# Attention over sorted edges: order of TensorE's work in a step, and which engine writes the bfloat16 parts

## The chip, the cores and the metric

One core of one Trainium2 chip runs the kernel. The metric is the device time of one execution in microseconds; the times shown are medians of several runs, and the profile is of one execution, taken by the hardware profiler. TensorE (PE) does matrix products, VectorE (DVE) and ScalarE (ACT) work element by element, GpSimd (POOL) issues the gathers, SyncE (SP) issues DMAs and counts landings.

## The reference

Four layers over 3125 nodes of 256 features and 50000 edges sorted by destination. The third, two rounds of graph attention (8 heads of 32), is where nearly all of the change lies:

```python
h = (x @ W).reshape(N, HEADS, HEAD_DIM)
alpha_s = jnp.einsum('nhc,hc->nh', h, a_src)
alpha_d = jnp.einsum('nhc,hc->nh', h, a_dst)
e = alpha_s[src] + alpha_d[dst]
e = jnp.where(e > 0, e, NEG_SLOPE * e)
m = jax.ops.segment_max(e, dst, num_segments=N)
ex = jnp.exp(e - m[dst])
denom = jax.ops.segment_sum(ex, dst, num_segments=N)
alpha = ex / (denom[dst] + 1e-16)
msg = h[src] * alpha[:, :, None]
out = jax.ops.segment_sum(msg, dst, num_segments=N)
```

Before it stand a relational convolution and a mixture of 16 experts, behind it a mixture of 4 experts; their work is not changed.

## The kernel before

**Tiling.** The edges stand in 196 blocks of 256, each block two halves of 128 (one edge for each partition). Nodes stand in 25 tiles of 128. A step is one block against one node tile, 221 steps in all (SU); eight steps make a chunk (CH = 8), and 28 chunks (NCH) make a layer of attention. There are two such layers, `pool_gat(0)`, `act_gat(0)` and so on, and then the same with 1.

**Gathers.** GpSimd issues two indirect DMAs for each block (L1416), which bring the rows of projected sources into a ring of 25 blocks; SyncE counts landings (L781). A block's place is free again when VectorE has weighed the steps that used it (semaphore `w_ok`).

**A chunk's way** goes through three iterations of one loop, the loop `for i in range(-2, NCH)` that all of `act_gat`, `pe_gat` and `dve_gat` run, with q = i + 2 the newest chunk, n = i + 1 the middle one, c = i the oldest:

- q: ScalarE copies the source scores of the eight steps out of the gathered rows (L1452, `scores`); TensorE turns them (L1483); VectorE runs a running maximum over sorted edges (L1618, `ends`); TensorE turns the result back (L1502, `maxima`); VectorE masks it (L1622) and splits it into three bfloat16 parts whose sum is the float32 value (`thirds`, L1551 to L1559: cast, subtract, cast, subtract, cast); 16 small products (L1511) bring the maxima to their nodes; VectorE adds the parts up and updates the table of running maxima (L1641 to L1659, `values`).
- n: VectorE computes the new table of each node's maximum behind the leaky slope (L1578, L1574, `tables`), split into three parts in the same way; 16 small products (L1494, `expand`) spread the table to the edges; VectorE computes the exponents (L1668 to L1684, `weights_of`); ScalarE takes the exponential (L1472); VectorE weighs the gathered rows (L1694, `weigh`, one instruction for each of the eight steps); TensorE sums the weighed rows by destination, steps 0 to 3 (L1523, L1524, `products`). A factor for sums that go on from the chunk before is computed and applied (L1469, L1708).
- c: TensorE's `products` of steps 4 to 7; VectorE adds all eight results to the accumulator (L1606, `adds`).

**Order.** Every engine takes its own instructions in program order. TensorE in an iteration: `scores(q)`, `products(c, 4, 8)`, `expand(n)`, `maxima(q)`, `products(n, 0, 4)`. ScalarE: `scores(q)`, the factor's exponential, `widen(n)` (L1460, a cast of the one-hot matrices to float32), the exponential of n, then three DMA issues for chunk n + 2 (L1424, L1428, L1432). VectorE: `tables(n)` alternating with `adds(c, 0, 4)` and `across(q)`; the scan of `ends(q)`; `weights_of(n)` alternating with the rest of `ends(q)`; then `weigh(n)` alternating with `adds(c, 4, 8)` and `values(q)`. `weave` takes one instruction of each sequence in turn. A `wait_ge` stops all that stands behind it on that engine. The step of `adds` on step j frees the result bank that `products` of step j + 4 needs.

Of the kernel before, what the change touches and what calls it, by code (L numbers as in the profile page):

```python
# [65 lines left out]
def weave(*chains):  # L66
    for _ in turns_of(*chains):
        pass

# [16 lines left out]
def build(nc, a, out):  # L86
    with ExitStack() as ctx:
# [353 lines left out]
        def dve_rows(i):  # L441
# [19 lines left out]
        s_in, s_rec, s_back, s_se, s_io, s_hi, s_mm, s_pos, s_raw, s_wd, s_end = (sem("sort_" + n) for n in (  # L461
            "in", "rec", "back", "se", "io", "hist", "mm", "pos", "raw", "used", "end"))
# [11 lines left out]
        def pool_sort():  # L474
# [15 lines left out]
            pool.memset(flagf[:, 1:2], 0.0).then_inc(s_end, 1)  # L490
            pool.wait_ge(s_end, 1)
# [415 lines left out]
        ix_ok, id_ok, fr_ok, ec_ok, er_ok = (sem(n) for n in ("ix_ok", "id_ok", "fr_ok", "ec_ok", "er_ok"))  # L907
# [76 lines left out]
        def dve_routing():  # L984
# [46 lines left out]
            vec.wait_ge(id_ok, 1)  # L1031
# [26 lines left out]
        def pe_routing():  # L1058
# [23 lines left out]
            mm.then_inc(id_ok, 1)  # L1082
# [261 lines left out]
        d_rep, d_ot, d_ht = sems("d_rep", 2), sems("d_ot", 2), sems("d_ht", 4)  # L1344
        have, more, more2, gone = *(act.alloc_register(n) for n in ("have", "more", "more2")), pool.alloc_register("gone")
# [7 lines left out]
        d_ob = sems("d_ob", 2)  # L1353

# [85 lines left out]
        def act_gat(L):  # L1440
            def scores(c):
                k = L * NCH + c
# [3 lines left out]
                act.reg_alu(more2, more, ET * (L + 1), ALU.add)  # L1446
                act.wait_ge(ld_ok, more2)
# [14 lines left out]
            for i in range(-2, NCH):  # L1462
                n, q = i + 1, i + 2
                if 0 <= q < NCH:
                    scores(q)
                if 0 <= n < NCH:
                    if n:
                        act.wait_ge(f_in, L * (NCH - 1) + n)
                        act.activation(fc, fc, ACT.Exp).then_inc(f_ok, 1)  # L1469
                    widen(n)  # L1470
                    act.wait_ge(x_in, L * NCH + n + 1)
                    act.activation(EX[n % 2], EE, ACT.Exp).then_inc(x_ok, 1)  # L1472
                    if n + 2 < NCH:
                        ends_and_places(act, L, n + 2)

        def pe_gat(L):
# [88 lines left out]
        def dve_gat(L):  # L1565
# [10 lines left out]
            def tables(c):  # L1576
# [4 lines left out]
                v = leaky(ln_, ln_, v)  # L1581
                yield
                if c:
# [3 lines left out]
                    yield  # L1587
                    vec.wait_ge(dv.sem, f)
                    vec.tensor_tensor(fc, lo_, ln_[:, 0:8], ALU.subtract).then_inc(f_in, 1)
                    vec.wait_ge(spread_ok, L * NCH + c)  # L1590

                def place(t):
                    o = TB[:, bass.ds(tb_.at(c * CH), 48 * CH)].rearrange("p (n c) -> p n c", c=48)
                    return o[:, :, 8 + 16 * t:16 + 16 * t]
# [793 lines left out]
```

## Time and profile before

| | |
|---|---|
| runs | 2678.91 us median of 3 (2675.39 to 2684.45) |
| the profiled execution | 2683.0 us, of which the span of the trace is 2681.2 us |
| busy in the span | PE 1931.7 us (72%), DVE 1566.8 (58%), POOL 1391.1 (52%), ACT 922.5 (34%) |
| first layer of attention | about 1303 us to 1861 us from the start of the span |
| second layer of attention | about 1906 us to 2466 us |

Times in rows are microseconds from the start of the span. A row of the timeline has start, length, engine, line, operation, operands by name and shape, a count, and in brackets the idle time of the engine before it with what ended it. Matrix products of float32 show two records each, and their ends are modelled, so lengths overlap the next start.

### The profile page before, as it was taken

What the parts mean: (1) busy time and instruction counts of PE and PEld (TensorE: products, weight loads), DVE (VectorE), ACT (ScalarE), POOL (GpSimd) and SP (SyncE); (2) the same over time, 40 slices, a digit from 0 to 9 for tenths busy, and PEclk for the clock granted to TensorE, in tenths of its full rate; (3) what the DMA queues carried; (4) which work ended last, traced back from release to release, by engine and by line L of the source; (5) the groups of instructions that cost most, each with busy time, mean ns of one, the idle gap of its engine ahead of it and who ended that gap; (6) DMA issues with size and microseconds to landing.
All of it is one profiled execution on the core that took longest, in us unless ns stands there. A gap on an engine that the chain in (4) does not pass through costs nothing.

```text
span 2681.2 us, 37834 instructions
## 1 busy us (share of the span) xinstructions
PE 1931.7 (72%) x10306; PEld 1539.3 (57%) x10306; DVE 1566.8 (58%) x5038; ACT 922.5 (34%) x2028; POOL 1391.1 (52%) x1415
## 2 busy tenths in 40 slices
PE   7999765666676699996366676665466666665799
PEld 5888644444345699996245554454344554554477
DVE  5200134344336655556378788788468787788744
ACT  4344599995001344443221111111311111112522
POOL 1100277777770234442477777770477777771233
PEclk9999878777765799998777888887778888787789
DMA  5544577775333799996455555550455555550000
GB/s 212 202 188 192 200 242 239 244 236 186 104 104 99 255 356 351 351 345 228 147 158 174 162 172 175 160 174 20 144 159 174 160 173 168 165 175 23 1 24 25
DMA packets 207423, 473.88 MB, mean 177 GB/s; under 512 B 33230, under 2 KB 100370, under 8 KB 200750
## 3 DMA queue, kind: packets, MB, share of 16 engines
q0 software_dynamic: 63520, 179.35, 23.3%
q1 hardware_dynamic: 112878, 190.07, 19.8%
q10 hardware_dynamic: 30816, 101.99, 10.7%
q8 instruction: 92, 1.51, 0.2%
q14 instruction: 117, 0.96, 0.1%
HBM read 367.19 MB, written 104.90 MB: 176 GB/s over the span
## 4 chain that ended last, share of the span: by engine, by line
PE 39%; POOL 26%; DVE 14%; issue 14%; DMA 4%; DVEq 2%; ACT 1%; POOLq 0%; SPq 0%; ACTq 0%
POOL arena L1416 13%; POOL arena L774 12%; PE banks L421 10%; PE banks L1209 9%; PE banks L1221 3%; PE banks L1523 3%; PE banks L1524 3%; DMA arena<-ht,srcT 2%; DVE arena L1694 2%; DVE arena L1606 2%; DMA arena<-tr,idx1T 1%; PE banks L1375 1%; DVE arena L1659 1%; PE banks L1494 1%; PE banks L2113 1%
## 5 line engine op out<-in xcount | busy, mean ns | idle before, releaser
L1416 POOL DMA_INDIRECT arena<-ht,srcT x784 | 777.1, 991 | 310.3 <-issue 232.8
L774 POOL DMA_INDIRECT arena<-tr,idx1T x392 | 374.9, 956 | 327.1 <-DMA tr<-arena 207.9
L802 PE MATMUL banks<-arena 128*128 x884 | 319.9, 517 | 186.0 <-SPq L781 169.9
L1523 PE MATMUL banks<-arena,XT 128*128 128x264 f32 x884 | 367.3, 506 | 113.3 <-DVE arena L1694 72.5
L802 PEld LDWEIGHTS banks<-arena 128*128 128x128 f32 x884 | 211.7, 257 | 294.0 <-issue 261.0
L1524 PE MATMUL banks<-arena,XT 128*128 128x264 f32 x884 | 338.9, 472 | 0.0
L1694 DVE TENSOR_TENSOR arena<-arena,nrmT 128x528 f32<-128x528 f32 x448 | 313.4, 702 | 20.3 <-ACT nrmT L1472 19.9
L1523 PEld LDWEIGHTS banks<-arena,XT 128*128 128x128 f32 x884 | 208.2, 249 | 178.8 <-DVE arena L1694 83.2
L421 PE MATMUL banks<-parts 128*128 128x512 f32 x1200 | 274.9, 391 | 4.7 <-DVE parts L381 4.7
L825 DVE TENSOR_TENSOR X<-X,banks 128x256 f32 x221 | 92.2, 417 | 312.4 <-PE banks L802 311.5
L421 PEld LDWEIGHTS banks<-parts 128*128 128x128 f32 x1200 | 225.9, 189 | 52.2 <-issue 5.3
L1524 PEld LDWEIGHTS banks<-arena,XT 128*128 128x128 f32 x884 | 217.0, 245 | 53.5
L1209 PE MATMUL banks<-arena 128*128 128x128 f32 x2080 | 245.2, 276 | 0.0
L1209 PEld LDWEIGHTS banks<-arena 128*128 128x128 f32 x2080 | 239.9, 193 | 0.0
L1452 ACT COPY xn<-arena 128x16 f32 x448 | 54.4, 202 | 465.0 <-SPq L781 458.1
L1606 DVE TENSOR_TENSOR arena<-arena,banks 128x264 f32 x442 | 188.7, 427 | 10.7 <-issue 0.8
L433 ACT COPY arena<-banks 128x512 f32<-128x512 f32 x200 | 116.8, 587 | 160.0 <-PE banks L421 155.0
L1098 POOL DMA_INDIRECT ys<-arena x65 | 64.9, 998 | 188.5 <-DVE arena L1277 188.5
L816 DVE TENSOR_SCALAR arena<-iorow,dlT,nrmT 128x128 f32<-128x128 f32 x442 | 138.5, 365 | 31.8 <-PE banks L421 31.8
L1483 PE MATMUL banks<-ident,xn 128*64 128x128 f32 x112 | 24.9, 307 | 177.4 <-ACT xn L1452 177.4
L750 ACT ACTIVATE arena<-iorow,dlT 128x128 bf16<-128x128 f32 x448 | 133.8, 386 | 11.3 <-ACT arena L741 11.3
L1511 PE MATMUL banks<-arena 128*128 128x25 bf16 x896 | 31.7, 177 | 128.9 <-issue 124.7
(364 smaller groups left out, 3099.6 us busy)
## 6 DMA issues: line engine op xcount, KB each, us to landing
arena<-in_L_ffn_w_dram SPq DMA_DIRECT2D x195, 512.0 KB, 5.9
tr<-arena SPq DMA_DIRECT2D x50, 1024.0 KB, 3.9
XT<-otd ACTq DMA_DIRECT2D x52, 512.0 KB, 3.9
arena<-ohd ACTq DMA_DIRECT2D x52, 512.0 KB, 5.8
arena<-dld ACTq DMA_DIRECT2D x28, 512.0 KB, 4.9
otd<-arena ACTq DMA_DIRECT2D x28, 512.0 KB, 4.8
ohd<-arena ACTq DMA_DIRECT2D x28, 512.0 KB, 3.1
arena<-ht,srcT POOLq DMA_INDIRECT x784
```

What stands on the lines that cost most here:

```text
L421: mm = ten.matmul(B[b][:, :], x[c][:, k, :], w[:, k, 2 * j:2 * j + 2, :].rearrange("p r d -> p (r d)"), start=(n == 0), stop=(n == 5))
L433: act.copy(stage[:, i % 2, j * 512:(j + 1) * 512], B[j % 6][:, :]).then_inc(ev_ok, 1)
L750: v = ac.put(act.activation(OHs[b][:, j * P:(j + 1) * P], iorow[:, :], ACT.Abs, scale=-1.0, bias=dlT[:, q:q + 1]))
L774: pool.indirect_dma_start(Gr[:, o:o + D], None, TR, bass.IndirectOffsetOnAxis(ap=idx1T[:, q:q + 1], axis=0)).then_inc(d_g[b % NG], 16)
L802: mm = ten.matmul(B[n][:, 0:D], OHr[:, n, h, :], Gr[:, h * D:][:, bass.ds(o, D)], start=(h == 0), stop=(h == 1))
L816: vec.tensor_scalar(OHr[:, n, h, :], iorow[:, :], dlT[:, q:q + 1], nrmT[:, q:q + 1], ALU.is_equal, ALU.mult).then_inc(oh_r, 1)
L1209: mm = ten.matmul(B[bank][:, h * P:(h + 1) * P], W[b][:, k, h * P:(h + 1) * P], xTt[c][:, k, :], start=(k == 0), stop=(k == 1))
L1416: pool.indirect_dma_start(Gall[:, o:o + ROW], None, HT[L], bass.IndirectOffsetOnAxis(ap=srcT[:, q:q + 1], axis=0)).then_inc(d_g[b % NG], 16)
L1523: ten.matmul(B[n][:, 0:MSG], OH[b][:, 2 * j, :], WG[:, j, 0, :], start=True, stop=False)
L1524: mm = ten.matmul(B[n][:, 0:MSG], OH[b][:, 2 * j + 1, :], WG[:, j, 1, :], start=False, stop=True)
L1606: ins = vec.tensor_tensor(o, o, B[j % 4][:, 0:MSG], ALU.add)
L1694: vec.tensor_tensor(WG[:, j].rearrange("p a (h c) -> p a h c", c=HW), gm, ex.to_broadcast([P, 2, 8, HW]), ALU.mult).then_inc(w_ok, 1)
```

## The change

- On TensorE, `expand(n)` moves from behind `products(c, 4, 8)` to the head of the iteration, ahead of `scores(q)`.
- The three bfloat16 parts of the table and of the scan's result are written by ScalarE copies (`parts_of_tables`, `parts_of_ends`); VectorE keeps the two subtractions of each. Each part waits for the engine before (`left_ok`, `part_ok`). ScalarE's order becomes: register loads for q, `parts_of_tables(n)`, the factor's exponential, `scores(q)`, `parts_of_ends(q)`, the exponential of n, the three DMA issues, `widen(q)`.
- On VectorE the first four `adds` start four turns later, behind the table's first instructions, and two turns of `ends` are empty.
- The mask column of the maxima moves from column 8 to 24, so that the three parts stand side by side, and one reduction over them takes the place of a copy and two additions in `values`.
- In the last chunk, `weigh` leaves out the three steps that don't exist (221 of 224).
- Three semaphores are merged with others (`s_end`, `id_ok`); no instruction goes with them.

```diff
         def act_gat(L):
-            def scores(c):
-                k = L * NCH + c
+            def offsets(c):
                 ga_.load(c * CH)
...
+            def parts_of_tables(c):
+                k = L * NCH + c
+                left, part = 5 * k + 2, 4 * k + 2
...
+                act.wait_ge(left_ok, left + 1)
+                act.copy(to[:, :, 8:16], heads_of(ln_)).then_inc(part_ok, 1)
+                act.wait_ge(left_ok, left + 2)
+                act.copy(to[:, :, 24:32], heads_of(tmid)).then_inc(part_ok, 1)
+                act.wait_ge(left_ok, left + 3)
+                act.copy(to[:, :, 40:48], heads_of(tmid)).then_inc(sp_ok, 1)
+
+            def parts_of_ends(c):
...
+                act.wait_ge(sm_ok, k + 1)
+                act.copy(SB[:, :, 0:8], SM).then_inc(part_ok, 1)
+                act.wait_ge(left_ok, 5 * k + 1)
+                act.copy(SB[:, :, 8:16], SM).then_inc(part_ok, 1)
+                act.wait_ge(left_ok, 5 * k + 2)
+                act.copy(SB[:, :, 16:24], SM).then_inc(sb_ok, 1)
...
                 if 0 <= q < NCH:
-                    scores(q)
+                    offsets(q)
                 if 0 <= n < NCH:
+                    parts_of_tables(n)
                     if n:
                         act.wait_ge(f_in, L * (NCH - 1) + n)
                         act.activation(fc, fc, ACT.Exp).then_inc(f_ok, 1)
-                    widen(n)
+                if 0 <= q < NCH:
+                    scores(q)
+                    parts_of_ends(q)
+                if 0 <= n < NCH:
                     act.wait_ge(x_in, L * NCH + n + 1)
                     act.activation(EX[n % 2], EE, ACT.Exp).then_inc(x_ok, 1)
                     if n + 2 < NCH:
                         ends_and_places(act, L, n + 2)
+                if 0 <= q < NCH:
+                    widen(q)
 
         def pe_gat(L):
...
+                if n_on:
+                    to_.load(n * CH)
+                    expand(n).then_inc(spread_ok, 1)
                 if q_on:
                     scores(q)
-                if n_on:
-                    to_.load(n * CH)
                 if c_on:
                     products(c, 4, 8).then_inc(pr_ok, 1)
-                if n_on:
-                    expand(n).then_inc(spread_ok, 1)
                 if q_on:
                     maxima(q)
...
             def tables(c):
...
-                v = leaky(ln_, ln_, v)
+                vec.wait_ge(dv.sem, v)
+                vec.scalar_tensor_tensor(ln_, ln_, 0.2, ln_, ALU.mult, ALU.max).then_inc(left_ok, 1)
...
+                vec.wait_ge(part_ok, 4 * k + 3)
+                vec.tensor_tensor(heads_of(tmid), heads_of(ln_), o[:, :, 8:16], ALU.subtract).then_inc(left_ok, 1)
...
+                vec.wait_ge(part_ok, 4 * k + 4)
+                vec.tensor_tensor(heads_of(tmid), heads_of(tmid), o[:, :, 24:32], ALU.subtract).then_inc(left_ok, 1)
...
             def ends(c):
...
-                yield from thirds(lambda t: SB[:, :, (0, 9, 17)[t]:(8, 17, 25)[t]], SM, SM, sb_ok, 0)
+                yield
+                vec.wait_ge(part_ok, 4 * k + 1)
+                vec.tensor_tensor(SM, SM, SB[:, :, 0:8], ALU.subtract).then_inc(left_ok, 1)
+                yield
+                yield
+                vec.wait_ge(part_ok, 4 * k + 2)
+                vec.tensor_tensor(SM, SM, SB[:, :, 8:16], ALU.subtract).then_inc(left_ok, 1)
+                yield
...
             def values(c):
...
-                u = dv.put(vec.tensor_copy(VV, pm[:, :, 17:25]))
+                u = dv.put(vec.tensor_reduce(VV, pm[:, :, 0:24].rearrange("p s (t h) -> p s h t", h=8), AX, ALU.add))
                 yield
-                for t in (9, 0):
-                    vec.wait_ge(dv.sem, u)
-                    u = dv.put(vec.tensor_tensor(VV, VV, pm[:, :, t:t + 8], ALU.add))
-                    yield
...
             def weigh(c):
...
-                for j in range(CH):
+                for j in range(steps_of(c)):
...
-                weave(tables(n) if n_on else none(), chain(adds(c, 0, 4) if c_on else none(), across(q) if q_on else none()))
+                weave(tables(n) if n_on else none(), chain(across(q) if q_on else none(), pause(4), adds(c, 0, 4) if c_on else none()))
```

## Rows read from the trace of the kernel before

**Rows 1.** Windows, both layers: us, busy of PE, PEld, DVE, ACT, POOL, granted clock, DMA.
```profile
1303.00:1861.00 558.00, 348.90 (x1892) 263.71 (x1892) 423.99 (x1591) 92.72 (x308) 387.75 (x392) 0.79 0.51 155
1906.00:2466.00 560.00, 349.97 (x1892) 264.29 (x1892) 431.64 (x1597) 92.04 (x308) 389.35 (x392) 0.79 0.51 154
```

**Rows 2.** Groups by line, first layer: busy us, mean ns of one, idle before and releasers.
```profile
L1416 POOL DMA_INDIRECT arena<-ht,srcT x392 | 387.7, 989 | 171.0 <-issue 116.4 <-DMA ht<-arena 51.9 <-SPq L781 1.5
```

**Rows 3.** The gathers' line, both layers: ns min/median/max, first and last start.
```profile
L1416 POOL DMA_INDIRECT arena<-ht,srcT x784: 949/953/1558, 1303.1 to 2413.9; - x196
```

**Rows 4.** Waits of the first layer: us in total, times, longest.
```profile
ACT xn L1452 <- SPq L781: 236.5, 27, 24.4
...
DVE xn L1668 <- PE banks L1494: 74.0, 28, 6.2
```

**Rows 5.** Timeline of ScalarE: the first and the last of the layer's 28 exponentials.
```profile
1350.09 0.31 ACT L1472 ACTIVATE nrmT<-xn 128x128 f32<-128x128 f32 x1 [3.43 <-DVE xn L1684]
...
1850.82 0.31 ACT L1472 ACTIVATE nrmT<-xn 128x128 f32<-128x128 f32 x1 [4.16 <-DVE xn L1684]
```

**Rows 6.** Timeline of one iteration behind the last gather, and the start of the next.
```profile
1824.54 0.22 DVE L1578 TENSOR_TENSOR arena<-arena 128x64 f32 x1
...
1825.34 0.68 PE L1523 MATMUL banks<-arena,XT 128*128 128x264 f32 x2 [1.64 <-DVE arena L1606]
...
1828.97 1.53 PE L1494 MATMUL banks<-arena,XT 128*128 x16
...
1830.43 0.34 PE L1502 MATMUL banks<-ident,xn 64*128 64x64 f32 x2
1830.54 0.29 DVE L1668 TENSOR_TENSOR xn<-banks,xn 128x128 f32<-128x128 f32 x1 [1.88 <-PE banks L1494]
1830.80 0.29 DVE L1622 TENSOR_TENSOR xn<-banks,laT 128x128 f32<-128x128 f32 x1
...
1833.13 0.23 DVE L1684 TENSOR_SCALAR xn<-xn 128x128 f32<-128x128 f32 x1
...
1833.39 0.31 ACT L1472 ACTIVATE nrmT<-xn 128x128 f32<-128x128 f32 x1 [4.37 <-DVE xn L1684]
1834.04 0.71 DVE L1694 TENSOR_TENSOR arena<-arena,nrmT 128x528 f32<-128x528 f32 x1 [0.34 <-ACT nrmT L1472]
...
1842.18 0.22 DVE L1578 TENSOR_TENSOR arena<-arena 128x64 f32 x1
```

**Rows 7.** Groups by line and shape, whole span: a ScalarE operation, a VectorE reduction.
```profile
L939 ACT ACTIVATE arena<-arena 128x64 f32<-128x64 f32 x1 | 0.3, 256 | 0.0
...
L933 DVE TENSOR_REDUCE arena<-arena 128x10 f32<-128x160 f32 x1 | 0.3, 322 | 0.4 <-ACT arena L939 0.4
```

**Rows 8.** Timeline of the last layer: VectorE waiting for ScalarE.
```profile
2542.78 0.69 ACT L2129 ACTIVATE parts<-banks,arena 128x512 fp32r<-128x512 f32 x1 [0.71 <-PE banks L2115]
...
2543.50 0.75 DVE L2146 TENSOR_SCALAR srcT<-banks,arena 128x512 f32<-128x512 f32 x1 [0.65 <-ACT parts L2129]
```

**Rows 9.** Timeline of TensorE: first chunk's spreads, and products behind a stop.
```profile
1344.48 2.26 PE L1494 MATMUL banks<-arena,XT 128*128 x16 [0.24 <-issue]
...
1770.09 0.41 PE L1483 MATMUL banks<-ident,xn 128*64 128x128 f32 x2 [3.85 <-ACT xn L1452]
1770.84 1.04 PE L1523 MATMUL banks<-arena,XT 128*128 128x264 f32 x2 [0.34 <-DVE arena L1606]
...
1776.16 0.56 PE L1494 MATMUL banks<-arena,XT 128*128 x16
```

**Rows 10.** Timeline of VectorE: the last chunk's additions.
```profile
1858.12 2.71 DVE L1606 TENSOR_TENSOR arena<-arena,banks 128x264 f32 x5 [0.25 <-PE banks L1524]
```

**Rows 11.** Timeline: a gather beside a VectorE cast, and the layer's last gather.
```profile
1795.61 0.95 POOL L1416 DMA_INDIRECT arena<-ht,srcT  x1 [0.30 <-issue]
1796.11 0.24 DVE L1555 CAST arena<-xn 128x128 bf16<-128x128 f32 x1
...
1809.05 0.95 POOL L1416 DMA_INDIRECT arena<-ht,srcT  x1 [0.30 <-issue]
```

More of the change, by code:

```diff
@@ L68, in weave, with pause @@
         pass
+def pause(n):
+    for _ in range(n):
+        yield
 def none():
@@ L460, in build @@
         recv = {k: (H if k == "nrm" else H.bitcast(I32))[0:RW, 0:4 * RL].rearrange("p (j k) -> p j k", k=4) for k in names}
-        s_in, s_rec, s_back, s_se, s_io, s_hi, s_mm, s_pos, s_raw, s_wd, s_end = (sem("sort_" + n) for n in (
-            "in", "rec", "back", "se", "io", "hist", "mm", "pos", "raw", "used", "end"))
+        s_in, s_rec, s_back, s_se, s_io, s_hi, s_mm, s_pos, s_raw, s_wd = (sem("sort_" + n) for n in (
+            "in", "rec", "back", "se", "io", "hist", "mm", "pos", "raw", "used"))
         def unsorted(eng, body):
@@ L906, in build @@
         d_gp = sem("d_gp")
-        ix_ok, id_ok, fr_ok, ec_ok, er_ok = (sem(n) for n in ("ix_ok", "id_ok", "fr_ok", "ec_ok", "er_ok"))
+        ix_ok, fr_ok, ec_ok, er_ok = (sem(n) for n in ("ix_ok", "fr_ok", "ec_ok", "er_ok"))
         d_cb, d_c2 = sems("d_cb", 2), sem("d_c2")
@@ L1446, in scores @@
                 act.reg_alu(more2, more, ET * (L + 1), ALU.add)
+            def parts_of_tables(c):
+                k = L * NCH + c
+                left, part = 5 * k + 2, 4 * k + 2
+                act.load([into], doff[48][0:1, c * CH:c * CH + 1])
+                o = act.snap(into, min_val=0, max_val=(NS - 1) * 48)
+                to = TB[:, bass.ds(o, 48 * CH)].rearrange("p (n c) -> p n c", c=48)
+                if c:
+                    act.wait_ge(spread_ok, k)
+                act.wait_ge(left_ok, left + 1)
[5 more added lines that the diff above has]
+            def parts_of_ends(c):
+                k = L * NCH + c
+                if c:
+                    act.wait_ge(mx_ok, k)
+                act.wait_ge(sm_ok, k + 1)
[4 more added lines that the diff above has]
+                act.copy(SB[:, :, 16:24], SM).then_inc(sb_ok, 1)
+            def scores(c):
+                k = L * NCH + c
                 act.wait_ge(ld_ok, more2)
@@ L1587, in tables @@
                     yield
+                k = L * NCH + c
+                o = TB[:, bass.ds(tb_.at(c * CH), 48 * CH)].rearrange("p (n c) -> p n c", c=48)
+                vec.wait_ge(part_ok, 4 * k + 3)
+                vec.tensor_tensor(heads_of(tmid), heads_of(ln_), o[:, :, 8:16], ALU.subtract).then_inc(left_ok, 1)
+                yield
+                if c:
                     vec.wait_ge(dv.sem, f)
                     vec.tensor_tensor(fc, lo_, ln_[:, 0:8], ALU.subtract).then_inc(f_in, 1)
[L1590 to L1594, printed above, removed]
[L1596 removed]
+                    yield
+                o = TB[:, bass.ds(tb_.at(c * CH), 48 * CH)].rearrange("p (n c) -> p n c", c=48)
+                vec.wait_ge(part_ok, 4 * k + 4)
+                vec.tensor_tensor(heads_of(tmid), heads_of(tmid), o[:, :, 24:32], ALU.subtract).then_inc(left_ok, 1)
+                yield
             def adds(c, j0, j1):
```

22 lines of the change are left out of this document (13 added, 9 removed).

## The prediction, made before the changed kernel ran

> **What bounds the kernel now.** I read the windows of the two attention layers first: VectorE is busy for about 76% of them, TensorE for 62%, GpSimd for 70%, and the granted clock of TensorE averages 0.79 [rows 1]. No engine is full, so the question is which chain sets the length of a chunk. The groups by line say that GpSimd's 392 gathers of a layer take 387.7 us and 116.4 us of issue between them, with hardly any wait for others [rows 2]. They run from 1303.1 to 1809.05 us, which is 507 us [rows 3, 11]. A chunk of eight steps out of 221 therefore gets its data every 18.3 us. The waits show ScalarE waiting for landed data in 27 chunks, 236.5 us, and VectorE waiting for the spreads in all 28, 74.0 us or 2.6 us each [rows 4]. The exponentials, one for each chunk, come every (1850.82 - 1350.09) / 27 = 18.55 us [rows 5]. So two things stand close together: the pace of the gathers and the engines' own chain.
>
> That chain can be read by itself in an iteration that starts behind the last gather [rows 6]. Counted from the table's first addition (1824.54) it runs: products of the old chunk at 0.80, spreads at 4.43, back-turn at 5.89, first addition of the weights at 6.00 after 1.88 us of waiting, mask at 6.26, clamp at 8.59, exponential at 8.85, first weighing at 9.50, next table at 17.64. The chain alone takes 17.6 us, and late data makes 18.55 of it on average.
>
> **The change part by part.** I build the same iteration in the new order, again from the table's first addition.
>
> *The parts of the table.* Before, VectorE wrote them in one run. Now addition, slope, copy, subtraction, copy, subtraction, copy cross between the engines five times. The four VectorE operations take 0.22 each [rows 6], the three ScalarE copies 0.26, as a ScalarE operation of the same shape [rows 7]. A crossing to ScalarE takes 0.03 (clamp to exponential) [rows 6], one back also 0.03 [rows 8]; 0.34 was seen as well, but there VectorE also loads registers [rows 6]. I take 0.03, as the nearest row without such a load, and keep 0.34 as upper bound. With 0.03 between the slope's operations this makes 0.88 + 0.78 + 0.18 = 1.85; with the upper bound 2.5. The first `adds` fill the gaps and cost nothing.
>
> The Trainium skill (VectorE: DVE Perf Modes, The TRN2 errata) gives ScalarE 224 fixed cycles of 1.2 GHz for an SBUF source and VectorE 58 of 0.96 GHz. An estimate from it puts a copy of 128 columns 0.10 us higher on ScalarE, where this trace has 0.31 against 0.24 [rows 6, 11]. By the page the three copies of the table would add 0.03 us each, some 5 us to the whole sum.
>
> *Spreads first.* The 16 small products took 1.46 us (1828.97 to 1830.43) [rows 6] and 2.2 us in the first chunk, which came out of a long stop [rows 9]. I take 1.46, as the work in front of them in the queue is short in both, and keep 2.2 as bound: end at 3.3.
>
> *Scores behind them.* ScalarE's copies of scores now stand behind the three parts and the factor's exponential; they are ready at about 3.0, hidden by the spreads. TensorE turns them in 0.41 [rows 9]: 3.7.
>
> *Products of the old chunk.* This is the crux. In TensorE's order they stand behind `scores(q)`, so they start at 3.7, not at 0.80. The four steps took 3.63 us at 2.4 GHz (1825.34 to 1828.97) [rows 6]. After a stop of 3.85 us they took 5.32 (1770.84 to 1776.16), the first records at twice the length, which is the 1.2 GHz level [rows 9]. Before, the stop in front of them was 1.64 us [rows 6]. Now it grows by the later start of 1.85 - 0.80 and by the 0.41 of score turns that filled it, to 3.1, and what follows it first is only the thin spreads. So I take 5.32: end at 9.05 (7.35 at the full clock).
>
> *What VectorE does meanwhile.* It has run the scan and the first addition of the weights by about 4.8. The next instruction in its order is the mask, which waits for the back-turn, and that stands behind the products. So the wait for the spreads is gone, and a longer one appears at the mask: from 4.8 to 9.4, with weights and everything behind them queued. Products to mask is 0.37 [rows 6].
>
> *Mask to exponential.* Before, first weight addition to exponential took 2.85 [rows 6]. The first addition (0.26) is now in front, the three casts (about 0.05 of slot each behind the dependent operations) go to ScalarE, beside VectorE's other weights: 2.5, exponential at 11.9. To the first weighing 0.65 as before: 12.6.
>
> *Weighing to the next table.* Before 8.14 (9.50 to 17.64) [rows 6]. A copy and two additions go, about 0.13 of issue each; a reduction of 192 elements comes, about 0.3 by one of 160 at 0.32 [rows 7]; two turns fewer leave about 0.25 less of single maxima at the end. I take 7.8: next table at 20.4.
>
> *Moved without cost.* `widen(q)` (ScalarE) now follows the exponential and the three DMA issues; 7.8 us of weighing cover it, and the DMAs stay where they were behind the exponential, nearly two chunks ahead of their use. If that cover went, the cast would delay the next table's parts. The three weighings left out in the last chunk save nothing: VectorE there waits 0.25 us for the products anyway [rows 10]. Bounds 0 and 2 us for a layer. The semaphores merged add no instruction.
>
> *The sum.* A chunk goes from 18.55 to 20.4, 1.85 us more, in 27 intervals: 50 us a layer. The first exponential comes about 1.5 us earlier, since the first spreads (2.2 us) no longer stand in front of its back-turn. In the last iteration there is no mask: from table to exponential 3.3 + 2.85 = 6.2 where 8.64 stood (1842.18 to 1850.82) [rows 5, 6], 2.5 less. That leaves 46 us a layer, 92 in all: 2683.0 + 92 = 2775 against the profiled execution. That one is 4 us over the median of the runs, so I say 2771. GpSimd will wait for room in its ring instead of setting the pace.
>
> **The rivals.**
>
> *Full clock.* If the spreads keep TensorE at 2.4 GHz, a chunk takes 18.7: 0.15 x 27 - 4 is nothing, and with some data still late 18.9 to 19.2, so 2679 to 2697. For it speaks that the stop of 1.64 us left the clock up; against it the longer stop.
>
> *Spreads at 1.2 GHz too.* With 2.2 us for them a chunk takes 21.1 and the run (2.55 x 27 - 4) x 2 = 130 us more, 2809.
>
> *Faster: VectorE's relief decides.* If the mask's wait were hidden, a chunk would lose the 1.88 us wait, about 0.8 of casts, 0.4 in the weighing: 14.5. Then the gathers alone set the pace, and only the 51 us behind the last gather (1810 to 1861) shrink, by 2.6 chunks of 3 us, 16 us in both layers: 2663. The point from which it decides is the products: they would have to be done by about 4.8 us, which needs them to start before 1.2. TensorE's order speaks against it; the 74 us of waits [rows 4] and VectorE's 76% speak for it.
>
> *Faster: gathers freed.* Suppose VectorE's casts hold up GpSimd while it writes descriptors. Mean over median is 36 ns in 784 gathers, 28 us if all of it went: 2651, and only if the gathers set the pace. A gather beside a cast took 0.95, the median [rows 3, 11], so it has little. That lockout is what the Trainium skill describes (DMA: Bandwidth & Descriptors, SWDGE vs HWDGE vs iDMA) for VectorE's two-port mode; the pair of rows doesn't show it.
>
> *No change.* The gathers hold the pace and the longer chain fits under it: 2679. It needs a chunk below 18.3.
>
> **How the numbers follow.** Forecast 0.55; spreads slow too 0.10; full clock 0.15, half of it within 0.3%; no change 0.05; relief 0.13; gathers 0.02. About 0.3% is what a measurement of this kernel can tell from no change. So slower 0.72, same 0.13, faster 0.15. The likeliest case alone, with the bounds of crossings, reaches from 2740 to 2810. The range from 2676 to 2820 takes in the full clock, no change and the slow spreads, and leaves out the faster cases and the far end of the slow ones.
>
> **What would show it.** Exponentials every 20 to 21 us. VectorE's wait on the spreads gone, a wait of 3 to 5 us at the mask on the back-turn in each chunk, and about 1 us at the scan. Products of steps 4 to 7 starting 3.5 to 4 us behind the table's first addition, their first records at twice the length. GpSimd waiting for the weighing for tens of us a layer. ScalarE hardly waiting for landed data. I am wrong if the mask doesn't wait, if exponentials come every 18.3 us or faster, or if the products start before the scores.

## The result, and the profile after

The changed kernel takes 2867.6 us (median of 8 runs, 2865.63 to 2869.3) against 2681.83 us for the kernel before in the same runs: a ratio of 1.0694 (95% interval 1.0681 to 1.0706), 186 us slower. I had said 2771, with a range that ended at 2820. The direction and the place were as forecast; the size was twice the forecast. The profiled execution has a span of 2864.6 us, 183.4 more than before.

First the exponentials, one for each chunk: the first and last of each layer in the timeline of ScalarE, kernel after (start, length, engine, line, operation, operands, idle before).

```profile
1349.68 0.31 ACT L1511 ACTIVATE nrmT<-xn 128x128 f32<-128x128 f32 x1
...
1942.09 0.31 ACT L1511 ACTIVATE nrmT<-xn 128x128 f32<-128x128 f32 x1 [4.99 <-DVE xn L1731]
...
2045.52 0.31 ACT L1511 ACTIVATE nrmT<-xn 128x128 f32<-128x128 f32 x1 [0.58 <-DVE xn L1731]
...
2639.31 0.31 ACT L1511 ACTIVATE nrmT<-xn 128x128 f32<-128x128 f32 x1 [5.03 <-DVE xn L1731]
```

They come every (1942.09 - 1349.68) / 27 = 21.94 us in the first layer and 21.99 in the second, where [rows 5] gave 18.55. From first to last the first layer grew by 592.41 - 500.73 = 91.7 us, the second about as much, and together that is the whole difference. The first exponential is where it was. So the loss is a price per chunk, paid in 54 intervals; the time between the layers and behind the second stayed within 0.6 us.

The waits of the first layer, kernel after, answer to [rows 4] (engine and line, what was waited for: us in total, times, longest):

```profile
...
DVE xn L1667 <- PE banks L1543: 126.0, 28, 5.5
...
PE banks L1535 <- ACT arena L1467: 106.2, 28, 5.1
DVE xn L1663 <- PE banks L1524: 83.6, 28, 23.2
...
POOL arena L1423 <- DVE arena L1741: 75.2, 20, 8.6
...
ACT xn L1487 <- SPq L786: 33.1, 3, 24.3
```

ScalarE's wait for landed data fell from 236.5 us in 27 chunks to 33.1 in 3: the gathers no longer set the pace. Instead GpSimd waits 75.2 us for VectorE's weighing (L1741) to free places in its ring. VectorE waits 126.0 us at the mask (L1667) for the back-turn (L1543), 4.5 us a chunk, where it had waited 74.0 us for the spreads. TensorE stops 106.2 us at the head of the iteration for ScalarE's third part (L1467).

One iteration shows the order of it. Timeline, kernel after, from the table's first addition to the next:

```profile
1600.50 0.23 DVE L1618 TENSOR_TENSOR arena<-arena 128x64 f32 x1
...
1600.76 0.22 DVE L1622 SCALAR_TENSOR_TENSOR arena<-arena 128x64 f32<-128x64 f32 x1
...
1601.16 0.24 ACT L1463 CAST arena<-arena 128x64 f32 x1 [4.47 <-DVE arena L1622]
1601.65 0.26 DVE L1632 TENSOR_TENSOR arena<-arena 128x64 f32<-128x64 f32 x1 [0.40 <-ACT arena L1463]
...
1602.03 0.24 ACT L1465 CAST arena<-arena 128x64 f32 x1 [0.63 <-DVE arena L1632]
1602.42 0.23 DVE L1640 TENSOR_TENSOR arena<-arena 128x64 f32<-128x64 f32 x1
...
1602.77 0.24 ACT L1467 CAST arena<-arena 128x64 f32 x1 [0.49 <-DVE arena L1640]
...
1603.16 2.33 PE L1535 MATMUL banks<-arena,XT 128*128 x16 [4.16 <-ACT arena L1467]
...
1605.40 0.60 PE L1524 MATMUL banks<-ident,xn 128*64 128x128 f32 x2
...
1605.79 1.09 PE L1564 MATMUL banks<-arena,XT 128*128 128x264 f32 x2
...
1610.98 0.61 PE L1564 MATMUL banks<-arena,XT 128*128 128x264 f32 x2
...
1611.96 0.34 PE L1543 MATMUL banks<-ident,xn 64*128 64x64 f32 x2
1612.34 0.29 DVE L1667 TENSOR_TENSOR xn<-banks,laT 128x128 f32<-128x128 f32 x1 [5.37 <-PE banks L1543]
...
1614.89 0.31 ACT L1511 ACTIVATE nrmT<-xn 128x128 f32<-128x128 f32 x1 [0.48 <-DVE xn L1731]
...
1615.54 0.71 DVE L1741 TENSOR_TENSOR arena<-arena,nrmT 128x528 f32<-128x528 f32 x1 [0.34 <-ACT nrmT L1511]
...
1623.32 0.23 DVE L1618 TENSOR_TENSOR arena<-arena 128x64 f32 x1
```

Read it against the iteration in [rows 6]. The parts go to and fro between VectorE and ScalarE. The sixteen spreads (L1535) follow a stop of 4.16 us and take 2.33. Then come the score turns (L1524), and only then, 5.29 us after the table's addition, the old chunk's products (L1564), first at double length. Behind them stands the back-turn, and for that VectorE waits 5.37 us at the mask with the weights behind it. All of this was forecast in kind, but the steps up to the mask are longer than I had them. In the mean over the iterations the products start 5.2 us behind the table's first addition, where 3.5 to 4 was forecast, and VectorE waits 2.0 us at the scan, where about 1 was.

### The profile page after: what moved, and what is told of

Its sections match the earlier page's. It is cut to its first block, busy times and chain, and to the rows that moved or that the text cites. A ratio compares the mean times of both kernels' runs of the same rounds, so it can differ in the third digit from the quotient of the medians.

```text
span 2864.6 us, 37986 instructions
## 1 busy us (share of the span) xinstructions
PE 2063.5 (72%) x10306; PEld 1633.7 (57%) x10306; DVE 1511.8 (53%) x4584; ACT 1008.3 (35%) x2364; POOL 1397.6 (49%) x1415
## 4 chain that ended last, share of the span: by engine, by line
PE 46%; DVE 18%; POOL 15%; issue 13%; DVEq 4%; DMA 2%; ACT 2%; ACTq 0%; POOLq 0%; SPq 0%
POOL arena L779 12%; PE banks L426 10%; PE banks L1214 8%; PE banks L1564 6%; PE banks L1565 5%; PE banks L1535 4%; DVE arena L1741 3%; PE banks L1226 3%; POOL arena L1423 3%; DVEq L701 2%; DVE arena L1706 2%; DVEq L704 1%; PE banks L1382 1%; PE banks L2160 1%; PE banks L1524 1%
## 5 line engine op out<-in xcount | busy, mean ns | idle before, releaser
L1564 PE MATMUL banks<-arena,XT 128*128 128x264 f32 x884 | 404.6, 553 | 71.8 <-DVE arena L1741 70.5
L1565 PE MATMUL banks<-arena,XT 128*128 128x264 f32 x884 | 373.6, 515 | 0.0
L1741 DVE TENSOR_TENSOR arena<-arena,nrmT 128x528 f32<-128x528 f32 x442 | 310.1, 704 | 20.3 <-ACT nrmT L1511 19.2
L1564 PEld LDWEIGHTS banks<-arena,XT 128*128 128x128 f32 x884 | 233.2, 280 | 135.0 <-DVE arena L1741 85.0
L1535 PE MATMUL banks<-arena,XT 128*128 x896 | 128.4, 212 | 214.0 <-ACT arena L1467 212.4
L1565 PEld LDWEIGHTS banks<-arena,XT 128*128 128x128 f32 x884 | 244.1, 276 | 65.9
L1535 PEld LDWEIGHTS banks<-arena,XT 128*128 128x128 bf16 x896 | 91.2, 102 | 267.2 <-issue 237.8
L1474 ACT CAST arena<-xn 128x128 bf16<-128x128 f32 x56 | 16.7, 298 | 429.5 <-DVE xn L1667 429.5
L1667 DVE TENSOR_TENSOR xn<-banks,laT 128x128 f32<-128x128 f32 x56 | 16.3, 292 | 251.1 <-PE banks L1543 251.1
```

The lines of the kernel that those rows point to most:

```text
L1535: mm = ten.matmul(B[4 + j % 2][:, 48 * (j // 2):48 * (j // 2) + 48], OT[b][:, j * P:(j + 1) * P], t, start=True, stop=True)
L1564: ten.matmul(B[n][:, 0:MSG], OH[b][:, 2 * j, :], WG[:, j, 0, :], start=True, stop=False)
L1565: mm = ten.matmul(B[n][:, 0:MSG], OH[b][:, 2 * j + 1, :], WG[:, j, 1, :], start=False, stop=True)
L1741: vec.tensor_tensor(WG[:, j].rearrange("p a (h c) -> p a h c", c=HW), gm, ex.to_broadcast([P, 2, 8, HW]), ALU.mult).then_inc(w_ok, 1 + CH ...
```

## The experiments

All ratios are against runs of the kernel before on the same chip. Four questions: is it the order; which of the orders; what are the spreads made of; and what is the rest of the change worth.

**1. The changed kernel with the three orders of before.** ScalarE still writes all six parts, and the reduction stays.

```diff
                     offsets(q)
+                    scores(q)
...
-                    scores(q)
                     parts_of_ends(q)
...
+                if q_on:
+                    scores(q)
                 if n_on:
                     to_.load(n * CH)
-                    expand(n).then_inc(spread_ok, 1)
-                if q_on:
-                    scores(q)
                 if c_on:
                     products(c, 4, 8).then_inc(pr_ok, 1)
+                if n_on:
+                    expand(n).then_inc(spread_ok, 1)
...
-                weave(tables(n) if n_on else none(), chain(across(q) if q_on else none(), pause(4), adds(c, 0, 4) if c_on else none()))
+                weave(tables(n) if n_on else none(), chain(adds(c, 0, 4) if c_on else none(), across(q) if q_on else none()))
```

> The changed kernel with the three orders of before: scores first on TensorE and ScalarE, spreads behind the old chunk's products, the first additions not delayed; ScalarE still writes the parts, the reduction and the left-out weighings stay. Theory A (the serial order costs the time): products start about 1 us behind the table's first addition again, the parts are ready at about 2.5 to 3 us and hidden by them, a chunk takes 17.2 us alone and about 18.4 at the gathers' pace: 2660 to 2690 us. Theory B (handing the parts between engines costs the time): a chunk stays above 20.5 us, 2790 us or more.

Measured: 2691.42 us, 1.0028 (1.0014 to 1.0042). The exponentials come every 18.6 us again. Of the loss of 6.9%, the three orders together carry all but 0.3%.

**2. The kernel before with TensorE's new order alone.** VectorE still writes the parts.

```diff
+                if n_on:
+                    to_.load(n * CH)
+                    expand(n).then_inc(spread_ok, 1)
                 if q_on:
                     scores(q)
-                if n_on:
-                    to_.load(n * CH)
                 if c_on:
                     products(c, 4, 8).then_inc(pr_ok, 1)
-                if n_on:
-                    expand(n).then_inc(spread_ok, 1)
```

> The kernel before with TensorE's order alone changed: spreads, scores, products, back-turn. VectorE still writes all parts, between the additions. Theory A: parts ready at 3.5, spreads to 5.9, scores to 6.3, products to 11.5 or 12.4, mask at 12 to 12.8, a chunk of 23 to 24 us: 2930 to 2980 us, slower than the changed kernel itself. Theory B: the order alone is worth little, below 2730 us.

Measured: 2963.13 us, 1.1049 (1.1031 to 1.1067). Its timeline, the same steps of an iteration:

```profile
1600.25 2.28 PE L1494 MATMUL banks<-arena,XT 128*128 x16 [5.60 <-DVE arena L1558]
...
1602.44 0.61 PE L1483 MATMUL banks<-ident,xn 128*64 128x128 f32 x2
...
1602.84 1.09 PE L1523 MATMUL banks<-arena,XT 128*128 128x264 f32 x2
...
1608.45 0.34 PE L1502 MATMUL banks<-ident,xn 64*128 64x64 f32 x2
1608.83 0.29 DVE L1621 TENSOR_TENSOR xn<-banks,laT 128x128 f32<-128x128 f32 x1 [4.82 <-PE banks L1502]
```

The same picture without ScalarE's parts: spreads of 2.28 us at the head, and a wait of 4.82 at the mask. TensorE's order alone costs 281 us (2963.13 - 2681.86). The other parts of the change do not cause the loss; around this order they win some 96 us of it back (2963.13 - 2867.6). Most of that is the start of the spreads, in the mean 2.55 us after the table's addition instead of 3.80, since VectorE no longer has the `adds` between the steps that lead to the parts (with these steps on VectorE and the `adds` behind them it is 2.30, experiment 7).

**3. The changed kernel with the products first on TensorE,** and then spreads, score turns, back-turn. ScalarE's and VectorE's orders are as changed.

```diff
                 if n_on:
                     to_.load(n * CH)
+                if c_on:
+                    products(c, 4, 8).then_inc(pr_ok, 1)
+                if n_on:
                     expand(n).then_inc(spread_ok, 1)
                 if q_on:
                     scores(q)
-                if c_on:
-                    products(c, 4, 8).then_inc(pr_ok, 1)
```

> The changed kernel with the old chunk's products back at the head of TensorE's iteration, then spreads, scores, back-turn; ScalarE's and VectorE's orders as changed. Theory (products behind spreads and scores are the cost): products start at about 1.5 us and run at the upper clock, spreads at 5.2, scores at 6.5, mask at 8, a chunk of about 19, 2690 to 2725 us. Rival (ScalarE's order, with scores behind the parts, costs as much): above 2780 us.

Measured: 2755.25 us, 1.0291 (1.0274 to 1.0308), between the two. Its timeline:

```profile
1599.38 0.68 PE L1564 MATMUL banks<-arena,XT 128*128 128x264 f32 x2 [3.65 <-DVE arena L1652]
...
1600.47 1.09 PE L1564 MATMUL banks<-arena,XT 128*128 128x264 f32 x2
...
1604.70 0.56 PE L1535 MATMUL banks<-arena,XT 128*128 x16
...
1605.11 0.39 PE L1524 MATMUL banks<-ident,xn 128*64 128x128 f32 x2
...
1605.60 0.68 DVE L1664 TENSOR_TENSOR_SCAN xn<-idx1T,banks 64x256 f32<-64x256 f32 x1 [4.59 <-PE banks L1524]
...
1606.71 0.29 DVE L1668 TENSOR_TENSOR xn<-banks,laT 128x128 f32<-128x128 f32 x1 [0.24 <-PE banks L1543]
```

Two things are to be seen. VectorE's wait has moved from the mask to the scan, 4.59 us, because the score turns now stand behind the products. These start late themselves: they wait 3.65 us for the additions (`adds`, L1652), which the change starts four turns later, and most of them run at double length. So the spreads were not the only thing in the wrong place. How the 64 us that are left over experiment 1 (2755.25 - 2691.42) divide between the order of the score turns and the delay of the additions was not run. And the same sixteen spreads, with the same addresses from registers, take 0.56 us here, a quarter of the 2.33 at the head of the iteration.

**4. Fixed addresses for the spreads, in the changed kernel.** All chunks spread the first eight tables; the spreading of each chunk's own table is left out. The count and the shape of the products stay.

```diff
-                    t = TB[:, bass.ds(to_.at(c * CH + j // 2), 48)]
+                    t = TB[:, 48 * (j // 2):48 * (j // 2) + 48]
```

> The changed kernel with the spreads reading the first eight slots of the table at fixed addresses, so that TensorE reads no register for them; each chunk's own table is not spread. Theory (address reading holds the spreads at 2.3 us): spreads of 0.6 to 0.9 us, a chunk 1.5 us shorter, products still 5 to 6.2, 2780 to 2795 us. Rival (the lower clock holds them): spreads stay over 2 us, 2860 us or more.

Measured: 2777.46 us, 1.0368 (1.0351 to 1.0385), 90 us less than the changed kernel. Its timeline of TensorE:

```profile
1611.38 0.57 PE L1535 MATMUL banks<-arena,XT 128*128 128x48 bf16 x16 [3.81 <-ACT arena L1467]
1612.33 0.41 PE L1524 MATMUL banks<-ident,xn 128*64 128x128 f32 x2 [0.38 <-ACT xn L1487]
1612.57 0.84 PE L1564 MATMUL banks<-arena,XT 128*128 128x264 f32 x2
1613.21 1.09 PE L1565 MATMUL banks<-arena,XT 128*128 128x264 f32 x2
...
1617.92 0.33 PE L1543 MATMUL banks<-ident,xn 64*128 64x64 f32 x2
```

At the same place, behind a stop nearly as long, the spreads take 0.57 us in place of 2.33. Now the score turns wait for ScalarE's copies (0.38), which the slow spreads had covered. So it is the addresses read from registers that make the spreads long at this place, not the stop.

**5. The stop filled, in the changed kernel:** 13 products of the identity with itself into free columns of a bank, ahead of the spreads.

```diff
                 if n_on:
+                    if c_on:
+                        for _ in range(13):
+                            ten.matmul(B[6][:, 256:256 + P], ident[:, :], ident[:, :], start=True, stop=True)
                     to_.load(n * CH)
```

> The changed kernel with 13 products of the identity by itself at the head of each iteration of TensorE, into a part of a bank that nobody reads, so that it has work while it waits for the parts. If the lower clock makes the spreads 2.3 us and the products 5.0 to 6.2: spreads 1.5, products 3.6, a chunk of about 19.5 us, 2720 to 2750 us. If the spreads are held by the addresses that TensorE reads from registers: they stay at 2.3 while the products fall to 3.6, a chunk of about 20.2, 2760 to 2790. If neither hangs on the clock: 2860 to 2880.

Measured: 2813.48 us, 1.0513 (1.047 to 1.0557), 54 us less than the changed kernel. Its timeline of TensorE:

```profile
1610.21 3.06 PE L1575 MATMUL banks<-ident 128*128 128x128 f32 x26
1613.70 2.23 PE L1535 MATMUL banks<-arena,XT 128*128 x16 [0.42 <-ACT arena L1467]
...
1616.26 1.09 PE L1564 MATMUL banks<-arena,XT 128*128 128x264 f32 x2
...
1619.54 0.61 PE L1564 MATMUL banks<-arena,XT 128*128 128x264 f32 x2
```

The stop shrinks to 0.42, and the spreads still take 2.23, at a granted clock of 0.92 (1613.70 to 1616.26): so neither the stop nor the clock is what makes them long. The products behind them start at double length here all the same (0.54 from 1616.26 to 1619.54). In 18 of 52 iterations products to back-turn took 3.66, the full-clock value, in the others 3.7 to 6.3, with a mean of 4.70 over all against 5.59.

What takes the time stands in the traces at the line of `Offsets.at`, which makes an address of a register (L704, L699 in the kernel before). The sequencer of TensorE (PEldq) carries out one register operation of 0.053 us for each spread. The rows of this line, with ns min/median/max, first and last start, are from the iterations shown of the changed kernel and of experiment 5, and then, for the kernel before, from the iterations of [rows 6] and of [rows 9]:

```profile
L704 PEldq FUSED_REGOPS  x16: 53/53/53, 1603.1 to 1605.2; - x16
...
L704 PEldq FUSED_REGOPS  x16: 53/53/53, 1613.6 to 1615.6; - x16
...
L699 PEldq FUSED_REGOPS  x16: 53/53/53, 1828.1 to 1830.2; - x16
...
L699 PEldq FUSED_REGOPS  x16: 53/53/53, 1771.6 to 1775.5; - x16
```

The table's third part in the last two, timeline of VectorE:

```profile
1827.88 0.20 DVE L1559 CAST arena<-arena 128x64 f32 x1
...
1771.41 0.20 DVE L1559 CAST arena<-arena 128x64 f32 x1
```

In all four the first operation starts when the third part is written (1603.01, 1613.55, 1828.08 and 1771.61), and not before. At the head of the iteration the spreads then follow them one by one, 0.13 us apart. In [rows 9] products ran until 1776.16, and all sixteen operations were done by then, so 0.56 us was left to see; in [rows 6] products ended at 1828.97, and 1.53 was left. In experiment 4 the trace has no such operation of TensorE.

**6. Both at once** (fixed addresses, so each chunk's own table isn't spread, and the stop filled).

> The changed kernel with both the fixed addresses and the 13 products that fill TensorE's stop; each chunk's own table is not spread. If spreads, clock and crossings are all that the sum missed, a chunk is parts 2.4, spreads 0.6, score turns 0.4, products 3.65 to 4.7, and the rest as measured: 18.6 to 19.7, 2690 to 2750 us. If something else is in it, more than 2770 us.

Measured: 2690.69 us, 1.0049 (1.0032 to 1.0065). Its timeline of TensorE:

```profile
1604.11 3.06 PE L1575 MATMUL banks<-ident 128*128 128x128 f32 x26
1607.45 0.57 PE L1535 MATMUL banks<-arena,XT 128*128 128x48 bf16 x16 [0.28 <-ACT arena L1467]
1608.69 0.41 PE L1524 MATMUL banks<-ident,xn 128*64 128x128 f32 x2 [0.67 <-ACT xn L1487]
1608.94 0.61 PE L1564 MATMUL banks<-arena,XT 128*128 128x264 f32 x2
...
1612.05 0.61 PE L1565 MATMUL banks<-arena,XT 128*128 128x264 f32 x2
1612.59 0.34 PE L1543 MATMUL banks<-ident,xn 64*128 64x64 f32 x2
```

The products stand at 0.61, the 2.4 GHz level, at a granted clock of 1.00; products to back-turn took 3.66 us in 51 of 52 iterations. Apart the two edits gained 90 and 54 us, together 177: the slow spreads cost their own time and, where the work before them had brought the clock up, the clock of the products behind them as well. With both gone the new order is within 0.5% of the old one.

The granted clock shows it. In the iteration of the changed kernel shown above it was 1.00 from the table's addition to the start of the spreads, 0.70 in the spreads, which stand behind the stop of 4.16 us, 0.51 from 1605.40 to 1610.98, and 1.00 again after these 5.6 us of products. The Trainium skill (TensorE: Matmul & The Clock Gate, What's actually happening) says that throttled is the default and activity releases it. The rise after work in this trace agrees.

**7. The table's parts back on VectorE,** in one run, in the changed kernel (`adds` nine turns later instead of four, so that nothing comes between the steps).

```diff
-                    parts_of_tables(n)
...
+                yield from thirds(place, heads_of(ln_), heads_of(tmid), sp_ok, v)
...
-                weave(tables(n) if n_on else none(), chain(across(q) if q_on else none(), pause(4), adds(c, 0, 4) if c_on else none()))
+                weave(tables(n) if n_on else none(), chain(across(q) if q_on else none(), pause(9), adds(c, 0, 4) if c_on else none()))
```

> The changed kernel with the table's three parts written by VectorE again, in one run ahead of the additions (which come nine turns later); the orders of TensorE and ScalarE and the parts of the maxima stay as changed. Theory (the crossings between engines cost 0.6 us of the 3.4 us that a chunk lost, the order the rest): parts ready at about 1.85 us in place of 2.4, a chunk of about 21.4, 2830 to 2845 us. Rival (the crossings are most of the loss): below 2780 us.

Measured: 2839.22 us, 1.0603 (1.0585 to 1.062), 28 us less than the changed kernel: the exponentials come every 21.45 us, 0.5 earlier. The spreads start 0.24 us earlier, and the products run 0.28 shorter. So the crossings are real and small; they are not the main loss.

**8 to 12. What is left of the change without its order.** Five kernels with the orders of before. Two with the reduction on VectorE's side alone:

```diff
-                dv.put(vec.tensor_copy(SB[:, :, 8:9], la))
+                dv.put(vec.tensor_copy(SB[:, :, 24:25], la))
...
-                u = dv.put(vec.tensor_copy(VV, pm[:, :, 17:25]))
+                u = dv.put(vec.tensor_reduce(VV, pm[:, :, 0:24].rearrange("p s (t h) -> p s h t", h=8), AX, ALU.add))
                 yield
-                for t in (9, 0):
-                    vec.wait_ge(dv.sem, u)
-                    u = dv.put(vec.tensor_tensor(VV, VV, pm[:, :, t:t + 8], ALU.add))
-                    yield
...
-                for j in range(CH):
+                for j in range(steps_of(c)):
```

The first of them also leaves out the three weighings of the last chunk (the last two lines), the second keeps them:

> The kernel before with the small parts of the change alone: the mask column behind the three parts, one reduction for a copy and two additions, three weighings left out in the last chunk. Weighing to next table falls from 8.1 to 7.8 us. The gathers keep the pace, so it shows only where no data is late and behind the last gather: 2665 to 2680 us.

> The kernel before with the mask column moved and the one reduction in place of a copy and two additions, and with the three weighings of steps that don't exist kept. In the run that also left these out, the chunk alone fell to 17.0 to 17.2 us, yet the gathers took 513 us a layer in place of 507 and the time rose by 0.3%. Theory (the chain was never what set the pace, and shorter turns of VectorE shift ScalarE's DMA issues onto more gathers): the same again, 2685 to 2692. Rival (what lengthened the gathers there was the end of a layer, where three weighings were missing): 2676 to 2681. Second rival (the chain counts in every chunk): 0.3 us less in 54 chunks, about 2662.

The parts of the maxima on ScalarE, between widening and the exponential, without and with the reduction (and the left-out weighings):

```diff
+            def parts_of_ends(c):
...
+                act.copy(SB[:, :, 0:8], SM).then_inc(part_ok, 1)
...
-                yield from thirds(lambda t: SB[:, :, (0, 9, 17)[t]:(8, 17, 25)[t]], SM, SM, sb_ok, 0)
+                vec.wait_ge(part_ok, 2 * k + 1)
+                vec.tensor_tensor(SM, SM, SB[:, :, 0:8], ALU.subtract).then_inc(left_ok, 1)
```

> The kernel before in its orders, with the bfloat16 parts of the maxima alone written by ScalarE, between widening and the exponential. Theory (the gathers set the pace): between 2672 and 2685, since only the 51 us of a layer behind its last gather, some 2.6 chunks, can shrink, by the casts that leave VectorE, 0.2 to 0.5 us a chunk, 3 us in all at most. Rival (VectorE's relief decides): 2640 to 2665. Second rival (the crossings hold the mask's parts and through them the small products): above 2690, with ScalarE waiting on VectorE's subtractions ahead of the exponential.

> The kernel before in its orders, with the parts of the maxima on ScalarE, the reduction, and the last chunk's three weighings left out. It is what is left of the change when the order of TensorE's work and the table's parts stay as before. Theory (gathers set the pace and lengthen with the reduction): 2683 to 2693. Rival (what VectorE saves adds up): 2655 to 2670.

And experiment 1 with a copy and two additions in place of the reduction:

```diff
-                u = dv.put(vec.tensor_reduce(VV, pm[:, :, 0:24].rearrange("p s (t h) -> p s h t", h=8), AX, ALU.add))
+                u = dv.put(vec.tensor_copy(VV, pm[:, :, 16:24]))
                 yield
+                for t in (8, 0):
+                    vec.wait_ge(dv.sem, u)
+                    u = dv.put(vec.tensor_tensor(VV, VV, pm[:, :, t:t + 8], ALU.add))
+                    yield
```

> The changed kernel with the three orders of before, ScalarE writing all six parts, and the copy and two additions in place of the reduction. With the reduction this took 2691. Theory (it is the gathers that grew longer there, by the reduction or by the earlier DMA issues that it brings): 2678 to 2686. Rival (the parts on ScalarE cost the rest): 2690 to 2700. Second rival (VectorE's relief of all six casts pays): 2660 to 2672.

| orders of before, and | reduction | us | ratio (95%) |
|---|---|---|---|
| no other change, weighings left out | yes | 2689.5 | 1.0031 (1.0021 to 1.0042) |
| no other change, weighings kept | yes | 2689.71 | 1.0036 (1.0023 to 1.0048) |
| maxima's parts on ScalarE, weighings left out | yes | 2688.28 | 1.0032 (1.0021 to 1.0043) |
| all parts on ScalarE, weighings left out (experiment 1) | yes | 2691.42 | 1.0028 (1.0014 to 1.0042) |
| maxima's parts on ScalarE | no | 2679.21 | 0.9994 (0.9984 to 1.0004) |
| all parts on ScalarE, weighings left out | no | 2677.71 | 0.9996 (0.9987 to 1.0004) |

The four with the reduction are 0.3% slower, the two without it equal to the kernel before. The first I had expected to be faster and was wrong; the left-out weighings, which I then suspected, make no difference. The groups by line say where it lies: the gathers' group, first layer, for the reduction alone (with weighings kept) and for all parts on ScalarE without it:

```profile
L1416 POOL DMA_INDIRECT arena<-ht,srcT x392 | 397.3, 1013 | 171.3 <-issue 117.6 <-DMA ht<-arena 52.1 <-DVE arena L1690 0.9
```

```profile
L1423 POOL DMA_INDIRECT arena<-ht,srcT x392 | 387.9, 989 | 172.0 <-issue 117.4 <-DMA ht<-arena 52.8 <-SPq L786 1.5
```

The idle time is the same, and GpSimd waits for nobody; each gather itself takes 1013 ns in the mean in place of 989, the value of [rows 2] (1006 to 1007 in the other three kernels with the reduction, 985 in the other one without). In both layers that is 794.6 against 776.3 us, and as the gathers set the pace in this order, it comes out in the time. Moving the casts to ScalarE frees VectorE, but neither the gathers of the first layer (505 to 507 us) nor its last two intervals, behind the last gather (17.4 to 17.6 us), get shorter by it than in the kernel before. No version beat the kernel before.

## Why the prediction was right in kind and wrong in size

**What bounds the kernel before**: right. Gathers and chain stand close together; the reduction alone brought the last two intervals of the first layer, behind its last gather, from 17.63 and 17.43 us to 17.15 and 17.02, and yet that kernel took 10 us more, with gathers that were 18 us longer in both layers together.

**The crux, products behind the score turns behind the spreads**: right, and shown both ways, by the order taken out (1.0028) and the order alone (1.1049). The wait at the mask is 4.5 us a chunk, where 3 to 5 was forecast. Experiment 6 puts a limit to it: with short spreads and products at the full clock the same order fits nearly under the gathers' pace (18.77 us a chunk).

**The sizes**: wrong. Means over the 52 iterations between a layer's first and last, from the table's first addition:

| step | forecast | after | miss |
|---|---|---|---|
| third part written | 1.85 | 2.40 | +0.55 |
| from there to the spreads' start | 0 | 0.15 | +0.15 |
| spreads | 1.46 | 2.28 | +0.82 |
| score turns | 0.41 | 0.40 | 0 |
| products to back-turn | 5.32 | 5.59 | +0.27 |
| mask | 9.4 | 11.20 | +1.80 in all |
| weighing to next table | 7.8 | 7.81 | 0 |
| next table | 20.4 | 22.22 | +1.82 |

1.82 us in these 52 iterations is 95 us, and the forecast missed by 2867.6 - 2771 = 97. What is left are small terms of either sign: the last interval of the first layer took 16.65 us where 17.9 was forecast, and the median lies 1 us above the profiled execution where I took it 4 below.

The step that failed first is *Spreads first*: "I take 1.46, as the work in front of them in the queue is short in both". The work in front wasn't short in [rows 6]: there the spreads stood behind 3.63 us of products, and only the part of their preparation that the products hadn't covered was seen. In the profile of before their length goes from 0.56 (behind products at double length, as in [rows 9]) over 1.53 [rows 6] to 2.26 (first chunk [rows 9], only the short score turns in front). I had both of these rows as well and put the longest down to the clock: the rival with slow spreads priced them rightly, at 2.2, for a reason that experiments 4 and 5 refute (a filled stop left them long at a granted clock of 0.92, fixed addresses made them short at a stop). So that its price came near was luck. The row to compare by was the first chunk's, where no long products hide the preparation. Another row spoke of it too: the sixteen small products that bring the maxima to their nodes (L1511), which have fixed addresses, took 0.58 us behind a stop of 2.25 us in the same iteration.

What the runs showed in its place is a preparation of some 2.1 us in TensorE's own sequencer, sixteen register operations, that begins when the table's third part is written. It fits 0.56 us where products ran past its end, 1.53 where they covered part of it, 2.33 behind a stop and 2.23 behind other work that had ended, and its absence fits 0.57 with fixed addresses.

*The parts of the table* failed second: the crossings were taken at 0.03 us, the lower bound, and measured at 0.12 to 0.25. In the iteration shown the first copy starts 0.18 after the slope ends (1600.98 to 1601.16), the first subtraction 0.25 after the copy, the second copy 0.12 after that. My 0.34 was an upper bound for both directions, and the range's working took it only by itself.

*Products of the old chunk*: 5.32 was taken; 26 of the 52 iterations lie near 5.0 and 25 near 6.2, where the clock came later. The mechanism (a longer stop, first records at double length) held.

*The first exponential 1.5 us earlier*: it came 0.4 earlier. *Mask to exponential, weighing to next table, left-out weighings*: as forecast within 0.2 us. The merged semaphores had no run of their own; the two kernels with them and without the reduction stayed at the time of before. **The rivals**: full clock, no change, relief of VectorE and freed gathers did not happen; slow spreads did, but not by the clock. With both low choices at their upper bounds at once, 2.2 for the spreads and 2.5 for the parts, the sum would have been 2771 + (0.74 + 0.65) x 54 = 2846, still 21 us under the measured time. The range took each bound alone and ended 48 us short.

## What to carry to other kernels

A length that you take for a moved instruction must come from a row where it stands as it will stand: the same work in front of it, and a wait that ends as late; the same sixteen products here take 0.56 us behind products and 2.3 behind a wait. On an engine that takes its work in order, put behind a wait that ends late only what needs it, and keep products whose data lies ready in front. And where several costs have lower and upper bounds, add up the bounds of one side too before the range is set.

## What the runs showed of the hardware that I had not expected

Products whose operand address is read from a register cost 0.14 us each behind a wait (2.28 / 16) and 0.035 with fixed addresses (0.57 / 16). The sequencer's register operation for each of them starts only when the wait is over. Filling the stop before that moment didn't change this. Only products that still ran afterwards hid it, in part or as a whole: with 3.63 us of them in front the sixteen took 1.53 us in [rows 6], but 2.27 in another iteration of the kernel before (at 2249.48), where the register operations began at 2249.3, with the products all but done.

With one reduction of 0.35 us in place of a copy and two additions of about 0.2 each, GpSimd's gathers take 12 to 18 us more in both layers together (791.2 in experiment 1 against 776.3 in the same kernel without the reduction, 794.6 with the reduction alone against 777.1 in the kernel before). The time does not lie beside the reduction itself: gathers during which no weighing of VectorE runs take 0.957 or 0.958 us in the mean, in the kernel before and in the six of experiments 1 and 8 to 12. Those that overlap a weighing take 1.04 us in the three of these kernels with the copy, and 1.09 to 1.11 in the four with the reduction. Gathers longer than 1.25 us, all but one in each kernel beside a weighing, number 31 or 32 against 52 to 66. Why more of them meet the weighings so with the reduction was not settled.
